# Four PSUM banks for key products and three for query products in a fused attention and mixture-of-experts block

## What was changed

Bank 7 moves from the front rotation to the back rotation. Front products use banks 3, 4, 5 all the time (before: 3, 4, 5 for the first 21, then 3, 4, 5, 7), back products use 0, 1, 2, 7 (before 0, 1, 2), and five banks as before once all query products are out. In each step the fourth query product now stands ahead of the fourth key product.

```diff
-        BACK_BANKS, WIDE_BANKS = (0, 1, 2), (0, 1, 2, 3, 4)
-        EARLY_BANKS, FRONT_BANKS, LATE_BANKS = (3, 4, 5), (3, 4, 5, 7), (5, 7)
+        BACK_BANKS, WIDE_BANKS = (0, 1, 2, 7), (0, 1, 2, 7, 3)
+        FRONT_BANKS, LATE_BANKS = (3, 4, 5), (4, 5)
...
-        FOUR = 21
...
             turn = front_turn[work]
-            if turn < FOUR:
-                return EARLY_BANKS[turn % len(EARLY_BANKS)]
             if turn < LATE:
-                return FRONT_BANKS[(turn - FOUR) % len(FRONT_BANKS)]
+                return FRONT_BANKS[turn % len(FRONT_BANKS)]
             return LATE_BANKS[(turn - LATE) % len(LATE_BANKS)]
...
                 if turn >= LATE:
                     pe.wait_ge(*front_read(turn - 1))
-                elif turn >= FOUR + len(FRONT_BANKS):
+                elif turn >= len(FRONT_BANKS):
                     pe.wait_ge(*front_read(turn - len(FRONT_BANKS)))
-                elif len(EARLY_BANKS) <= turn < FOUR + len(EARLY_BANKS):
-                    pe.wait_ge(*front_read(turn - len(EARLY_BANKS)))
...
                         queries(n + 2)
                         if vu >= 0:
                             values(vu, vg, vt)
+                        queries(n + 3)
                         keys(u, g, t, 3)
-                        queries(n + 3)
```

## The computation

```python
q, k, v = split_heads(h @ Wq), split_heads(h @ Wk), split_heads(h @ Wv)
qc, kc = q - q.mean(-1), k - k.mean(-1)
cov = einsum('bhsd,bhtd->bhst', qc, kc) / D
q_var, k_var = var(q, ddof=1), var(k, ddof=1)
scores = cov + q_var[..., :, None] * k_var[..., None, :] / D
out = einsum('bhst,bhtd->bhsd', softmax(scores), v)
x = x + ga * (out @ Wo)
h = layernorm(x) * (1 + cb) + sb
# top-2 routing: per expert e, on the rows that chose it
y = (xin @ W[e]) * silu(xin @ V[e]) @ W_out[e]
x = x + gb * (sum over the chosen experts of y * weight)
```

## The kernel as it stood

| what | value |
|---|---|
| time, median of 3 runs | 310.94 us (310.38 to 311.05) |
| the profiled execution's own time | 310.86 us |
| its span | 309.0 us |
| PE (TensorE matmul) busy | 254.6 us, 82% |
| DVE (VectorE) busy | 237.2 us, 77% |
| ACT (ScalarE) busy | 177.7 us, 57% |
| chain that ended last | PE 39%, DVE 31%, issue 9%, POOL 8%, ACT 7%, DMA 5% |

### Its profile

One profiled execution on the slowest core, in us unless ns is written; L12 is line 12 of the kernel. 1 busy time (PEld: TensorE's weight loads), 2 busy tenths in 40 slices (PEclk: granted clock), 3 DMA queues, 4 the chain that ended last, 5 costly groups with the idle time before them and its releaser, 6 DMA issues.

```text
span 309.0 us, 5182 instructions
## 1 busy us (share of the span) xinstructions
PE 254.6 (82%) x1622; PEld 111.0 (36%) x1622; DVE 237.2 (77%) x639; ACT 177.7 (57%) x355; POOL 128.0 (41%) x151
## 2 busy tenths in 40 slices
PE   6768796989888898999998999999988697999200
PEld 5334231211221232322232322232316597799100
DVE  4977798999999999999999999999322550344146
ACT  3354253876888879687778777878893220233000
POOL 7224755998003923004603103704007854066600
PEclk9598798897999999999999999999999979999855
DMA  7254200167611351012353352500000001401185
GB/s 203 56 193 148 84 0 1 36 199 293 238 58 59 117 174 58 3 57 80 128 193 97 104 191 71 170 2 1 4 0 20 8 9 26 123 34 51 47 256 151
DMA packets 30074, 28.93 MB, mean 94 GB/s; under 512 B 5023, under 2 KB 24926, under 8 KB 29792
## 3 DMA queue, kind: packets, MB, share of 16 engines
q1 hardware_dynamic: 25712, 25.12, 25.3%
q0 software_dynamic: 1536, 2.05, 2.0%
q10 hardware_dynamic: 2800, 1.44, 1.6%
HBM read 15.12 MB, written 14.52 MB: 96 GB/s over the span
## 4 chain that ended last, share of the span: by engine, by line
PE 39%; DVE 31%; issue 9%; POOL 8%; ACT 7%; DMA 5%; POOLq 1%; SPq 0%; ACTq 0%
DVE neg_max L961 17%; PE ps L1448 12%; PE ps L1436 10%; ACT probs L804 5%; PE ps L1425 4%; POOL choice_rows L681 4%; POOL slot_rows L644 3%; DVE xn L896 2%; PE ps L1346 2%; PE ps L1367 2%; DVE max_pair L973 1%; PE ps L1330 1%; DMA qk<-choice_rows 1%; PE ps L1633 1%; DMA x_sb<-in_L_attn_x 1%
## 5 line engine op out<-in xcount | busy, mean ns | idle before, releaser
L961 DVE TENSOR_REDUCE neg_max<-ps 128x1 f32<-128x512 f32 x256 | 158.8, 679 | 4.6 <-PE ps L1425 4.1
L804 ACT ACTIVATE probs<-ps 128x512 f32<-128x512 f32 x256 | 136.7, 601 | 37.1 <-PE ps L1436 36.9
L1436 PE MATMUL ps<-q_op,k_op 56*128 56x512 bf16 x256 | 79.1, 391 | 10.9 <-ACT probs L804 7.9
L1425 PE MATMUL ps<-k_op,q_op 54*128 54x512 bf16 x256 | 83.1, 395 | 3.8 <-DVE neg_max L961 2.7
L1448 PE MATMUL ps<-probs,v_op 128*32 128x512 f32 x512 | 69.2, 613 | 2.1 <-ACT probs L804 2.1
L1436 PEld LDWEIGHTS ps<-q_op,k_op 56*128 56x128 bf16 x256 | 18.9, 94 | 88.7 <-ACT probs L804 74.8
L644 POOL DMA_INDIRECT slot_rows<-routed,dest x32 | 31.7, 991 | 43.0 <-DVE dest L1132 34.5
L1425 PEld LDWEIGHTS ps<-k_op,q_op 54*128 54x128 bf16 x256 | 19.6, 94 | 27.8 <-DVE neg_max L961 23.6
L1377 PE MATMUL ps<-ident 128*128 128x128 f32 x191 | 25.7, 296 | 3.2 <-DMA slot_rows<-routed,dest 1.6
L541 POOL COPY v_op<-v_raw 128x128 f32<-128x128 f32 x16 | 4.5, 291 | 53.0 <-PE ps L1448 47.7
L1377 PEld LDWEIGHTS ps<-ident 128*128 128x128 f32 x191 | 24.0, 155 | 4.3 <-issue 2.7
(11 more groups left out here) (168 smaller groups left out, 309.6 us busy)
## 6 DMA issues: line engine op xcount, KB each, us to landing
q_op<-q_stack SPq DMA_DIRECT2D x32, 108.0 KB
k_op<-k_stack SPq DMA_DIRECT2D x32, 108.0 KB
choice_rows<-sq SPq DMA_DIRECT2D x2, 1024.0 KB, 7.3
q_stack<-qk_part SPq DMA_DIRECT2D x4, 384.0 KB, 2.5
k_stack<-qk_part SPq DMA_DIRECT2D x4, 384.0 KB, 2.5
slot_rows<-xn SPq DMA_DIRECT2D x2, 528.0 KB, 3.9
probs<-slot_rows SPq DMA_DIRECT2D x4, 264.0 KB, 3.8
x_sb<-in_L_attn_x SPq DMA_DIRECT2D x4, 256.0 KB, 4.7
```

The costliest lines, as they stand in the source:

```text
L804: nc.scalar.activation(probs[:, t % 2, h, :], ps[:, back_bank("key", n), :], ACT.Exp).then_inc(exp_ok, 1)
L961: nc.vector.tensor_reduce(out=neg_max[:, n // QT % 2, col:col + 1], in_=ps[:, front_bank("query", n), :], axis=AX.X, op=ALU.max, negate=Tr ...
L1425: mm(ps[:, front_bank("query", n), :], q_op[rows, u % G, h % HS, t * P:(t + 1) * P], k_op[rows, u % G, h % HS, :], start=True, stop=True). ...
L1436: mm(ps[:, back_bank("key", n), :], k_op[rows, g, h % HS, t * P:(t + 1) * P], q_op[rows, g, h % HS, :], start=True, stop=True).then_inc(ke ...
```

## A guess before measuring

VectorE was taken to bound about 60 to 215 us; perhaps 0.2 us of waiting back and 0 to 0.2 at the end, against 0.1 to 0.2 lost early, made about -0.2 us: 310.7 us, range 309.4 to 312.2.

## Timing with the edit

Run time went up by 1.1%.

With the change the kernel takes 314.58 us (median of 4 runs, 312.73 to 320.88) against 311.0 us before. The ratio is 1.0106, 95% interval 1.0064 to 1.0148: slower by about 3.3 us, outside the range of 309.4 to 312.2 us.

A forecast was written before the change was run, and what follows sets the result against it.

The forecast's parts named there:

- VectorE's row maxima bound the kernel from about 60 to 215 us.: In the two middle stretches VectorE is busy 49.32 and 49.66 of 50 us, nearly all with row maxima.
- The key products' waits for an exponential go away and TensorE runs ahead until a query bank holds it.: In TensorE's queue, 56.1 us in 82 waits at the weight load are removed; waits only move.
- Three banks are 1.8 us of maxima, the longest stretch without a query product is 0.99 or 1.09 us, so VectorE stays fed.: TensorE may be only three reads ahead, about 1.8 us; value products (0.99 us) and side products (1.09 us) are shorter.
- The cost would be in gaps after the side products, at worst twelve of 0.15 us.: VectorE dry after side products and at low clock: 12 gaps give 312.7 us; slower by over 0.2% had chance 0.28.
- The lead at the end grows from 1.6 us to 1.8.: At the end of the maxima, the 28 key products behind the last query product start 0 to 0.2 us earlier.
- The lead phase before 50 us is held up by 0.1 to 0.2 us.: Before 50 us, fewer query banks may hold the last modulation rows up by 0.1 to 0.2 us.

## Looking back

### Why the prediction was wrong

The main cause of the slower time is the missing fourth query bank. With query products cut to three banks and nothing else changed the kernel was slower by 1.41% (interval 0.71 to 2.12; the full change 1.06%); with the new order alone it was not slower (ratio 0.9965). With the change and one query bank fewer still, two, it took 355.4 us. Below, a unit is a stretch of 16 maxima and a step a quarter of it.

- *VectorE's row maxima bound the kernel from about 60 to 215 us.* Right, and it is why the loss comes through: in a unit with hardly any other work VectorE before worked through 16 maxima in 9.65 us, with the change in 9.94 us, with no break that the list of waits would name.
- *The key products' waits for an exponential go away and TensorE runs ahead until a query bank holds it.* Right: 56.1 us of such waits became 66.6 us of waits of query products for a maximum. None of it made the kernel faster than before, as ScalarE wasn't the limit. With three query banks, though, the fourth key bank does help: in the old order the units from 55 to 217 us lost 5.0 us against the kernel before with three banks for each, and 3.7 with four for keys (one trace of each).
- *Three banks are 1.8 us of maxima, the longest stretch without a query product is 0.99 or 1.09 us, so VectorE stays fed.* This is the step that failed. It compared the lead with the length of the products in between. What the traces show to count is the whole way from the end of one maximum to the moment at which the product behind the values products can be read: 0.05 us until the query product that takes the freed bank goes out, 1.31 us to the next query product (0.3 us until the values products start and 0.99 us of them), 0.4 us until it can be read, 1.76 us in all (from a maximum that ended at 92.19 us to the one that started at 93.98 us it was 1.79). And three banks give less than 1.8 us: maxima in full flow start 0.598 us apart, and the next one starts 0.09 us before the last one ends, so the third after it is due 3 x 0.598 - 0.09 = 1.70 us after that end. The product is thus late by 0.06 to 0.09 us even in a unit with hardly any side work. There the overlap was lost in three of four steps, which makes nearly all of the unit's 0.3 us. With two banks the same sum makes it late by 1.76 - 1.11 = 0.65 us a step, and 0.69 was measured (3.08 us for 2.39): 0.60 us of standing still and 0.09 of lost overlap. Where the values products were cut to 0.3 us a step, that unit was back at 9.98 us with three banks (10.27 with the long ones), though the granted clock was lower (0.84 between 85 and 100 us).
- *The cost would be in gaps after the side products, at worst twelve of 0.15 us.* Too narrow. It came in every unit between 78 and 217 us, 2.6 us in all: 0.3 to 0.5 us in units where VectorE has mostly maxima and 0.1 to 0.2 us in those where it has much work of its own, which presumably gives TensorE time to fill the banks. In the two units with the routing the 0.1 is a net figure: VectorE waited 0.46 us for products there, but two short operations at the unit's start, one of which waits for GpSimd, took 0.75 us in place of 1.38. They are short in all three kernels with three query banks and the long values products (0.70 to 0.75 us) and long in the two with four (1.38 and 1.39), so part of what the missing bank costs is hidden in the total time.
- *The lead at the end grows from 1.6 us to 1.8.* It shrank to 1.1 us. In both kernels the last query product stands behind values products; with the change VectorE came for it 0.4 us after it had gone out, at once when it could be read, so no lead was left to hand on, and the end of attention gained nothing.
- *The lead phase before 50 us is held up by 0.1 to 0.2 us.* It wasn't: the transfer of the first maxima left at 49.59 us for 49.64 before. The cost lay right behind it. TensorE stood still for that transfer for some 2 us, and then its granted clock was low, 0.66 of full between 50 and 60 us (0.83 before). At half the clock the values products took 1.93 us, VectorE waited 0.9 us for a product there, and 1.3 us were lost in one unit. In the unit from 66 to 78 us 0.8 us came back, so about 0.5 us remained, but not because three banks did well there. The kernel before had a low clock in that unit (0.85 between 70 and 80 us, after 1.00); the kernel with the new order alone had 1.00 and took 11.64 us for it in place of 12.37. And the two short operations at its start, which run beside GpSimd, took 2.02 us before and 0.90 after. Without these two differences, 0.7 and 1.1 us, the unit would by estimate have come out about 1.0 us longer with the change. Whether the change caused the longer low stretch is open: the granted clock between 50 and 60 us was 0.66 to 0.67 in the three kernels with three query banks and long values products and 0.83 in the two with four, but 0.83 again with two query banks. It can't explain the 2.6 us behind 78 us, where the clock was 1.00 in both kernels up to 217 us.

The Trainium skill, in "Perfetto Trace Analysis", section "Optimization Strategy", says that the same gap repeating on the engine that should be saturated can mean too few PSUM buffers. The kernel with two query banks shows it plainly, 0.60 us in every step. With three banks the trace has hardly such a gap to see, 9.94 us of unbroken busy time for 9.65, so here the gap is the wrong thing to look for and the spacing of the starts the right one.

### What to carry to other kernels

Count the banks that an in-order queue needs from the whole return path: from the end of the read that frees a bank, through everything that stands in the queue ahead of the refill, to the first moment at which the new product can be read. Compare it with the distance between two starts of the reader times the number of banks, less what two reads overlap (here 1.76 us against 1.70 with three banks), and keep some tenths of a microsecond over. The bank belongs to the pair whose reader bounds the stretch, however long the list of waits of the other pair is. And measure a saturated engine by marks in its own stream, as lost overlap is booked as busy time; before two such lengths are compared, take out the operations that wait for another engine.

### What the runs showed of the hardware

A short VectorE operation on two SBUF operands can wait for GpSimd and shows the wait as its own length. In the kernel with the new order alone, first GpSimd's line, then VectorE's:

```profile
99.37 2.13 POOL L554 TENSOR_TENSOR qk_rest<-qk,qk_part 128x1024 f32<-128x1024 f32 x1
```

```profile
99.45 2.09 DVE L973 TENSOR_TENSOR max_pair<-neg_max,max_pair 128x16 bf16<-128x16 f32 x1
```

An operation of 0.17 us took 2.09 us and ended with GpSimd's, and the unit that starts there took 12.7 us, against 11.3 in the kernel before. There the same operation came at 98.96 us, 0.02 us ahead of GpSimd's, and took 0.17 us. A shift of some tenths of a microsecond anywhere ahead thus moves the time by more than 1 us either way, close to the size of the effects studied here, and may be part of why executions of one kernel differ. The kernel with the change and short values products shows the same at 97.29 us, 1.95 us beside a GpSimd operation of 2.12. The Trainium skill, in "SBUF — State Buffer", section "SBUF: two separate sides", describes the port pair that the two engines share as an exclusive lock held for the whole instruction; the 2.09 us agree.

With values products of a third of the length TensorE's granted clock fell to about two thirds of full on average between 110 and 150 us (0.66 and 0.62; it was 1.00 with the long ones), and neither kernel gained from the shorter products.
